# Moving one field block per unit from VectorE to ScalarE, and the last adds of the join from GpSimd to VectorE

**Profiler page.** One profiled execution on the slowest core, in us unless ns is written; L12 is line 12 of the kernel. 1 busy time (PEld: TensorE's weight loads), 2 busy tenths in 40 slices (PEclk: granted clock), 3 DMA queues, 4 the chain that ended last, 5 costly groups with the idle time before them and its releaser, 6 DMA issues.

```text
span 1346.8 us, 21658 instructions
## 1 busy us (share of the span) xinstructions
PE 1247.0 (93%) x5752; PEld 985.7 (73%) x5752; DVE 1180.9 (88%) x3489; ACT 862.3 (64%) x2765; POOL 1059.0 (79%) x958
## 2 busy tenths in 40 slices
PE   0079999999999999999999999999999999999997
PEld 0057777787778877787777877788777877788776
DVE  1269999988999899988999889998999889998981
ACT  1137776657766687657676577666876577665772
POOL 7758878888888878888888888888788887655562
PEclk9989999999999999999999999999999999999998
DMA  7752422213222242212422232222422132211000
GB/s 219 171 116 69 91 78 63 72 56 76 58 65 69 62 94 70 68 42 56 95 72 64 57 76 73 52 67 62 99 69 64 47 62 82 72 60 60 7 1 1
DMA packets 146064, 95.54 MB, mean 71 GB/s; under 512 B 110720, under 2 KB 119478, under 8 KB 145510
## 3 DMA queue, kind: packets, MB, share of 16 engines
q1 hardware_dynamic: 134788, 89.01, 23.8%
q0 software_dynamic: 9984, 2.58, 2.8%
q10 hardware_dynamic: 1168, 2.56, 0.5%
HBM read 86.43 MB, written 10.79 MB: 72 GB/s over the span
## 4 chain that ended last, share of the span: by engine, by line
DVE 36%; PE 33%; issue 13%; POOL 11%; ACT 3%; SPq 2%; DMA 1%; DVEq 0%; POOLq 0%; ACTq 0%
DVE scaled_y L625 27%; PE p_y L927 7%; PE p_y L928 7%; PE p_y L929 7%; POOL emb L466 6%; PE p_top L839 5%; DVE prod L570 4%; DVE prod_low L582 4%; ACT scaled_y L699 2%; PE p_cross L828 1%; POOL scaled_y L484 1%; POOL scaled_y L480 1%; ACT x_diag L708 1%; POOL scaled_y L476 1%; PE p_x L908 1%
## 5 line engine op out<-in xcount | busy, mean ns | idle before, releaser
L625 DVE SCALAR_TENSOR_TENSOR scaled_y<-p_y,x0R,scaled_y 128x128 f32<-128x128 f32 x2944 | 803.1, 339 | 72.1 <-PE p_y L929 55.1
L699 ACT ACTIVATE scaled_y<-p_y,x0R 128x128 f32<-128x128 f32 x2048 | 582.6, 377 | 172.2 <-PE p_y L929 163.1
L927 PE MATMUL p_y<-w_high,x_high 128*128 128x512 f32 (+1 forms) x1280 | 551.8, 431 | 21.4 <-DVE scaled_y L625 16.0
L929 PE MATMUL p_y<-w_high,x_low 128*128 128x512 f32 (+1 forms) x1280 | 499.6, 390 | 0.0
L928 PE MATMUL p_y<-w_low,x_high 128*128 128x512 f32 (+1 forms) x1280 | 499.3, 390 | 0.0
L466 POOL DMA_INDIRECT emb<-in_tbl,ids_sb x273 | 287.3, 1052 | 78.2 <-issue 67.9
L927 PEld LDWEIGHTS p_y<-w_high,x_high 128*128 128x128 f32 x1280 | 241.6, 189 | 131.1 <-DVE scaled_y L625 72.5
L677 ACT ACTIVATE prod_high<-prod 128x512 fp32r<-128x512 f32 (+2 forms) x224 | 143.2, 639 | 238.7 <-DVE prod L570 233.1
L929 PEld LDWEIGHTS p_y<-w_high,x_low 128*128 128x128 f32 x1280 | 241.1, 188 | 51.8
L928 PEld LDWEIGHTS p_y<-w_low,x_high 128*128 128x128 f32 x1280 | 243.0, 190 | 44.8
L484 POOL TENSOR_TENSOR scaled_y<-scaled_y 128x512 f32<-128x512 f32 x128 | 192.8, 1506 | 40.7 <-DVE scaled_y L625 27.4
(11 more groups left out here) (58 smaller groups left out, 770.6 us busy)
## 6 DMA issues: line engine op xcount, KB each, us to landing
pair_b<-x_twice SPq DMA_DIRECT2D x32, 702.0 KB
pair_b<-x_twice SPq DMA_DIRECT2D x32, 468.0 KB
pair_a<-x_twice SPq DMA_DIRECT2D x32, 234.0 KB
pair_b<-x_twice SPq DMA_DIRECT2D x32, 234.0 KB
x_twice<-emb SPq DMA_DIRECT2D x64, 78.0 KB, 3.8
emb<-in_tbl,ids_sb POOLq DMA_INDIRECT x273
pair_b<-x_twice SPq DMA_DIRECT2D x32, 88.0 KB
x_rows<-emb_df ACTq DMA_DIRECT2D x8, 312.0 KB, 3.8
```

The costliest lines, as they stand in the source:

```text
L625: dve.scalar_tensor_tensor(total, p_y[k % YBANKS][:, i * P:(i + 1) * P], x0R[:, UG * g + u, f:f + 1], total, ALU.mult, ALU.add).then_inc(s ...
L699: last = act.activation(scaled_y[:, n % RING, a, i, :], p_y[k % YBANKS][:, i * P:(i + 1) * P], ACT.Copy, scale=x0R[:, UG * g + u, BF * b + ...
L927: pe.matmul(bank, x1_high[:, g % 2, columns], high, start=True, stop=False)
L929: pe.matmul(bank, x1_low[:, g % 2, columns], high, start=False, stop=True).then_inc(y_ready, 1)
```

**Timings so far.**

| what | value |
|---|---|
| device time, median of 3 (range) | 1345.07 us (1343.46 to 1350.25) |
| the profiled execution: time, span | 1348.6 us, 1346.8 us |
| TensorE matmul busy | 1247.0 us (93%) |
| VectorE busy | 1180.9 us (88%) |
| GpSimd busy | 1059.0 us (79%) |
| ScalarE busy | 862.3 us (64%) |
| chain that ended last | DVE 36%, PE 33%, issue 13%, POOL 11%, ACT 3% |

**Computes.**

```python
e = jnp.stack([tbl_f[ids[:, f]] for f in range(39)], axis=1)        # (1024, 39, 16)
xk, outs = e, []
for W in (f0, f1, f2):                                              # three layers, 128 maps each
    z = jnp.einsum('bfd,bgd->bfgd', e, xk).reshape(b, f * g, d)
    xk = jnp.einsum('bpd,pm->bmd', z, W)
    outs.append(xk)
z = jnp.sum(jnp.concatenate(outs, axis=1), axis=-1)                 # (1024, 384)
h = jnp.concatenate([z, dense_ctx], axis=1)
h = jnp.maximum(h @ W_top1 + b_top1, 0.0)
h = jnp.maximum(h @ W_top2 + b_top2, 0.0)
y = h @ W_top3
```

**Modification.** ScalarE scales blocks 0, 2, 4, 6 and 8 (20 fields) in place of blocks 0, 3, 5 and 7; VectorE accumulates 19 fields in place of 23. GpSimd joins ScalarE's last four blocks by three additions of 512 columns. Eight strips are left, the four of VectorE's sums and the four of GpSimd's, and VectorE adds them into x2T with one reduction, placed behind block 8 of the next unit. The last unit isn't joined by GpSimd: VectorE reduces its 20 strips. ScalarE waits for this reduction, and no more for GpSimd, before it reuses one of the three strip buffers. The strip buffers grow by a quarter; for that, the second buffer of gathered rows shares its memory with the tower's activations.

```diff
-    BY_ACT = (0, 3, 5, 7)
+    BY_ACT = (0, 2, 4, 6, 8)
...
-    JOINS = 5
+    JOINS = 3
+    FOLD_AT = 8
...
-        emb_1 = sb("emb_1", [P, F, D])
...
-        r3 = sb("r3", [P, P])
-        h1 = sb("h1", [P, M1, P])
-        h2 = sb("h2", [P, M2, P])
+        top = sb("top", [P, M1 + M2 + 1, P])
+        h1, h2, r3 = top[:, 0:M1, :], top[:, M1:M1 + M2, :], top[:, M1 + M2, :]
+
+        emb_1 = top.rearrange("p k b -> p (k b)")[:, 0:F * D].rearrange("p (f d) -> p f d", d=D)
...
                 pool.wait_ge(scaled, ACTS * n + 3)
                 pool.tensor_tensor(blocks[:, 1], blocks[:, 1], blocks[:, 2], ALU.add).then_inc(joined, 1)
-
-                pool.wait_ge(scaled, ACTS * n + 4)
-                pool.wait_ge(joined, JOINS * n + 1)
+                pool.wait_ge(scaled, ACTS * n + 5)
+                pool.tensor_tensor(blocks[:, 3], blocks[:, 3], blocks[:, 4], ALU.add).then_inc(joined, 1)
...
+                pool.wait_ge(joined, JOINS * n + 2)
                 pool.tensor_tensor(blocks[:, 1], blocks[:, 1], blocks[:, 3], ALU.add).then_inc(joined, 1)
-
-                pool.wait_ge(summed, SUMS * (n + 1))
-                pool.wait_ge(joined, JOINS * n + 2)
-                pool.tensor_tensor(blocks[:, 1], blocks[:, 1], blocks[:, 0], ALU.add).then_inc(joined, 1)
-                pool.wait_ge(joined, JOINS * n + 3)
-                pool.tensor_tensor(blocks[:, 1, 0:2], blocks[:, 1, 0:2], blocks[:, 1, 2:4], ALU.add).then_inc(joined, 1)
...
-                pool.wait_ge(joined, JOINS * n + 4)
-
-                wait(pool, cross_summed, UG * (group(c, g) - 1))
-                pool.tensor_tensor(x2T[:, g % 2, u, :], blocks[:, 1, 0, :], blocks[:, 1, 1, :],
-                                   ALU.add).then_inc(joined, 1)
...
+            def fold(n):
+
+                g, u = n // UG, n % UG
+                dve.wait_ge(joined, JOINS * (n + 1))
+                wait(dve, cross_summed, UG * (g - 1))
+                dve.reduce_sum(x2T[:, g % 2, u, :], scaled_y[:, n % RING, 0:2].rearrange("p a b n -> p n (a b)"),
+                               AX.X).then_inc(folded, 1)
...
+                        if k % BLOCKS == FOLD_AT and (c or g or k >= BLOCKS):
+                            fold(unit(c, g, k // BLOCKS) - 1)
...
-                    wait(act, joined, JOINS * (n - RING + 1))
+                    wait(act, folded, n - RING + 1)
...
-                    pe.wait_ge(joined, JOINS * (n + 1))
+                    pe.wait_ge(folded, n + 1)
```

More of the change, by code:

```diff
@@ L213, in build_cin_tower @@
         joined = sem("joined")
+        folded = sem("folded")
         parts_ready = sem("parts_ready")
@@ L256, in rows_of @@
         def rows_of(c):
-            return (emb_1, ids_1) if c == 1 else (emb, ids_sb)
+            return (emb_1, ids_1) if c == 1 else (emb[:], ids_sb)
         def wait_gathered(eng, c):
@@ L476, in join @@
                 pool.tensor_tensor(blocks[:, 1], blocks[:, 1], blocks[:, 2], ALU.add).then_inc(joined, 1)
-                pool.wait_ge(scaled, ACTS * n + 4)
-                pool.wait_ge(joined, JOINS * n + 1)
-                pool.tensor_tensor(blocks[:, 1], blocks[:, 1], blocks[:, 3], ALU.add).then_inc(joined, 1)
-                pool.wait_ge(summed, SUMS * (n + 1))
-                pool.wait_ge(joined, JOINS * n + 2)
-                pool.tensor_tensor(blocks[:, 1], blocks[:, 1], blocks[:, 0], ALU.add).then_inc(joined, 1)
-                pool.wait_ge(joined, JOINS * n + 3)
-                pool.tensor_tensor(blocks[:, 1, 0:2], blocks[:, 1, 0:2], blocks[:, 1, 2:4], ALU.add).then_inc(joined, 1)
+                pool.wait_ge(scaled, ACTS * n + 5)
+                pool.tensor_tensor(blocks[:, 3], blocks[:, 3], blocks[:, 4], ALU.add).then_inc(joined, 1)
                 if UG * g + u == GATHERS_FROM and has_second_next(c):
                     gather_waits(c + 2)
-                pool.wait_ge(joined, JOINS * n + 4)
-                wait(pool, cross_summed, UG * (group(c, g) - 1))
-                pool.tensor_tensor(x2T[:, g % 2, u, :], blocks[:, 1, 0, :], blocks[:, 1, 1, :],
-                                   ALU.add).then_inc(joined, 1)
+                pool.wait_ge(joined, JOINS * n + 2)
+                pool.tensor_tensor(blocks[:, 1], blocks[:, 1], blocks[:, 3], ALU.add).then_inc(joined, 1)
             gather_waits(0)
@@ L503, in body @@
                 for i in range(U):
-                    join(c, i // UG, i % UG)
+                    if not (c == LASTC and i == U - 1):
+                        join(c, i // UG, i % UG)
                     if i >= GATHERS_FROM:
@@ L595, in x1_in, with fold_last @@
                                p_x1[:].rearrange("p (u j d) -> p u j d", d=D, j=J), AX.X).then_inc(parts_ready, 1)
+            def fold(n):
[4 more added lines that the diff above has]
+                               AX.X).then_inc(folded, 1)
+            def fold_last():
+                n = U * CHUNKS - 1
+                dve.wait_ge(scaled, ACTS * (n + 1))
+                dve.wait_ge(summed, SUMS * (n + 1))
+                dve.reduce_sum(x2T[:, (GRP - 1) % 2, UG - 1, :], scaled_y[:, n % RING].rearrange("p a b n -> p n (a b)"),
+                               AX.X).then_inc(folded, 1)
             def r1_out(c):
@@ L651, in _ @@
             chunks(dve, body, None)
+            fold_last()
         @block.scalar
@@ L660, in rows_copy @@
                     act.wait_ge(rows_stored, 16 * c)
-                act.activation(emb_df[:].rearrange("p d f -> p f d"), rows_of(c)[0][:], ACT.Copy).then_inc(emb_copied, 1)
+                act.activation(emb_df[:].rearrange("p d f -> p f d"), rows_of(c)[0], ACT.Copy).then_inc(emb_copied, 1)
             def rows_store(c):
@@ L722, in r3_out @@
                 act.wait_ge(top_summed, top_use(c, 0) + 1)
-                act.activation(r3[:], p_top[:, 0:P], ACT.Copy).then_inc(top_evac, 1)
+                act.activation(r3, p_top[:, 0:P], ACT.Copy).then_inc(top_evac, 1)
             def h1_out(c):
@@ L851, in top1 @@
                 pe.matmul(p_top[:, cols], wt1[:, 1, cols], cross[:, F, :], start=False, stop=False)
-                pe.matmul(p_top[:, cols], wt1[:, 2, cols], r3[:], start=False, stop=False)
+                pe.matmul(p_top[:, cols], wt1[:, 2, cols], r3, start=False, stop=False)
                 last = pe.matmul(p_top[:, cols], wt1_dense[:, cols], dense_T[:, bass.ds(c * P, P)],
```

**Forecast.** VectorE, nearly level with TensorE, was taken to bind three groups of four. The trade cost zero to 0.2 us per unit, GpSimd's relief returned 0.15 to 0.2; net about 0.1 us for 96 units: 1335 us, range 1308 to 1364.

**Outcome.** The edit cost 4.4% of the run time.

The changed kernel took 1405.88 us (median of 4 runs, 1404.51 to 1409.25) against 1347.2 us before: a ratio of 1.0441, 95% interval 1.0404 to 1.0477. It is 59 us slower.

What follows compares the result with a forecast made beforehand.

Steps and rivals of the forecast that it cites:

- The size of the reduction: VectorE's added reduction of 1,024 elements per unit: estimated at 1.15 to 1.3 us, against four strips of 1.11 us taken away.
- the way to the slower side: VectorE's reduction reads with a 512-byte stride: at 1.5 us or more, 1370 us; chance of over 0.5% slower 0.25.
- VectorE's busy time as the bound: In three groups of four, only what VectorE gains or loses, in 96 of the 128 units, moves the end.
- The 10 us that the prediction hoped for: Whole kernel: a net gain of about 0.1 us per unit for 96 units, giving 1335 us.
- The relief from GpSimd: VectorE's products wait for GpSimd's additions; a quarter less adding gives VectorE 0.15 to 0.2 us per unit back.
- Strict alternation: Blocks alternating strictly between ScalarE and VectorE should spare TensorE a few short waits caused by VectorE's pairs; no size given.
- ScalarE's larger share: ScalarE gains four strips, about 1.1 us per unit, and has room: busy 30.68 of 36.50 us.

Runs made afterwards that it cites:

- run 35: Not a label, 35 is microseconds: changed kernel with its reduction over one strip and GpSimd's three additions over one column; 1311.94 us.

**Why the prediction was wrong.**

**The main cause.** The kernel became 59 us slower because VectorE's new reduction takes 1.99 us in one piece in every unit, and TensorE waits behind it for its PSUM banks. With the reduction cut to a single strip (0.274 us), and all else as changed, the kernel took 1350.5 us in place of 1405.88 us: 55 of the 59 us. TensorE's idle time between 400 and 1200 us rose from 11.0 to 42.8 us, by 4.0% of that stretch. Part of the loss, at most some 14 us (an estimate from the mean granted clock, 0.985 for 0.995), is a lower clock of TensorE, which was seen behind some of these waits.

**The size of the reduction, the term that failed first.** The prediction priced it at 1.15 to 1.3 us, from a reduction of 512 contiguous elements that took 0.680 us; that one reads a PSUM bank and gives 32 sums. The new one took 1.99 us, since it steps 512 bytes from element to element. With the same number of floats read contiguously it took 1.206 us, as estimated, and the kernel 1366.97 us. The prediction had named the step as the way to the slower side, from 1.5 us on and with 1370 us as its time. The condition came true; as the price of a reduction of 1.99 us that time was too low.

The Trainium skill, on the page SBUF — State Buffer, in the section Door 1: The DMA port swizzle, says that SBUF has lines of 16 bytes and that a step that leaves the line at each access pays a penalty. The trace agrees that the step costs: 1.99 us strided and 1.206 us contiguous; no run tried a step within a line.

**VectorE's busy time as the bound.** The prediction multiplied what VectorE gains or loses per unit by 96 units, because VectorE was busy for 34.95 us of a group of 36.50 us. It was right about where the loss would be: the chunk's first group, with the layer-3 and tower matmuls, went from 44.5 to 44.1 us, the second from 36.5 to 38.8 us, and the other two from 36.7 to 39.8 and from 38.4 to 40.9 us. That is 7.5 us a chunk, or some 60 us over eight chunks (an estimate from this one). It was wrong about the price. With the contiguous reduction, of the size that the prediction assumed, VectorE's busy time was that of before, 1185.7 for 1180.9 us, and the kernel was 1.5% slower, not 10 us faster. From there, 0.93 us less per unit (the reduction of one strip) gave 16.5 us, and 0.79 us more (the step) cost 39 us. By the prediction's rule (an estimate: the difference from its middle value of 1.225 us, times 96, on 1335 us) the three reductions of 0.274, 1.206 and 1.99 us give 1244, 1333 and 1408 us; the kernel took 1350.5, 1366.97 and 1405.88 us. That the last one fits is luck. What would fit all three is that TensorE may run five banks ahead, so that a short piece in VectorE's order is partly covered, and a long one is not. When the reduction was cut in two pieces of 1.07 us, VectorE's busy time hardly changed, and the kernel took 1386.71 us: 19 us came back, by shorter waits and a higher clock together. One of the two pieces also stood earlier, so that the length alone is not shown to be the reason.

**What there was to gain.** The 10 us that the prediction hoped for were there to be had, but not by this trade. With the reduction cut to one strip and GpSimd's additions to one column, TensorE was busy 796.6 of 800 us, and the kernel took 1311.94 us. That is 35 us below the kernel before, and close to all that this side of the kernel can return. TensorE's idle time in the kernel before, 11.0 of 800 us, would have said 18 us for the whole execution: its many short waits are in part hidden by matmuls that count as busy until after the next has begun.

**The relief from GpSimd.** The prediction's mechanism held: VectorE's products wait for GpSimd's additions. With the reduction over one strip, cutting the additions to one column brought the products to 0.68 us, and the kernel from 1350.5 to 1311.94 us. What failed was to price it by the amount of adding. The prediction expected 0.15 to 0.2 us per unit back for a quarter less. In the changed kernel the products and low parts took 351.8 us in place of 385.9 us, which is 0.27 us per unit and more than expected; but with the contiguous reduction they took 380.2 us and with one strip 406.8 us, at the same additions. Where VectorE had less other work, more of its products fell on an addition; which ones collide is a matter of the order in time, and that was not varied by itself. One low part took 3.21 us across two additions in a row. Not every one that meets an addition is held: in the changed kernel 55 products and low parts lay all but wholly within additions; 40 of them took 0.67 to 0.70 us, and 15 took 1.62 to 1.97 us. What decides between the two is not shown.

The Trainium skill, on the page GPSIMD Engine Reference, in the section Key points, says that GpSimd shares its SBUF interfaces with VectorE, and that they contend at VectorE instructions with two SBUF inputs. The trace agrees: products and low parts, with two, had means of up to 1.09 us beside whole additions (with the split alone) and 0.68 us with additions of one column; the contiguous reductions, with one input, kept to 1.197 to 1.216 us beside whole additions.

**Strict alternation.** It was to spare TensorE a few waits. The split alone, without the reduction, took 1353.21 us, 0.47% more than before, although it freed VectorE of 139 us of strips; 51 us of those went back into held products. The waits for a bank did become fewer, 26 for 96 in 800 us, but longer. ScalarE's larger share, the prediction's last point, does little harm: with one strip and the additions of one column ScalarE has that share too, and TensorE idles for only 3.4 us of 800. All of these are waits for ScalarE's diagonal matrices (x_diag), which were 1.5 us before.

**What to carry to other kernels.**

Price a reduction by its layout: look whether its inner step is contiguous, and take a row with that step, or count on two thirds more than a contiguous one, as here. Where one engine is busy 98 to 99% of the time, first ask what relief elsewhere can return at most, and ask it by a run with the other work cut to nothing: the idle time said 18 us here, and the run 35 us. Then ask of every new piece of work how long it is in one go, against the lead that the buffers give. Work that another engine's instructions hold up cannot be priced by shares of busy time: see which instructions are held, and test the gain with the other engine's work cut to nothing.

**What the runs showed of the hardware.**

- A VectorE reduction of 1,024 fp32 elements in SBUF into 128 sums took 1.206 us contiguous and 1.99 us with a step of 512 bytes; 512 elements with that step took 1.075 us.
- A VectorE operation with two SBUF inputs that starts about when a GpSimd addition of 512 columns does (1.31 us) can stay held through a second addition that follows at once: 3.21 us for 0.68 us of work.
- Waits of TensorE can be followed by a lower clock, but not each of them is. In the kernel with the reduction of one strip the two matmuls that follow the first one behind a wait of 1.50 us took 0.63 us each, where they took 0.39 to 0.40 us ahead of it, and that stretch of 41.80 us had a mean granted clock of 0.96: for part of it the lower of the two levels, 1.2 GHz. In the changed kernel the two behind a wait of 2.11 us took 0.39 and 0.40 us. The mean clock of a whole run was 0.985 in the changed kernel, and 0.995 before and with the reduction in halves, where no matmul waited over 1.0 us for VectorE in the steady stretch.
